# Moving the gathers, the routing steps and the output transpose to other stages of a fused attention and mixture kernel

## The edit

Only the places of work in the engines' programs change, and with them three waits. In the last attention block the first tile's gather moves from units 2 to 4 to units 6 to 8, the second tile's from 8 to 10 to 10 to 12, and norm3 of a tile runs in one piece at the start of unit 9 or 13. In a mixture tile finish of the tile before moves from stage 3 to stage 2 and comes ahead of prepare 1, which is at stage 3; low is at stage 2; the routing steps start at stage 4, some of them ahead of the stage's weighing; the output's statistics, rstd4 and norm4 come one stage earlier.

```diff
--- before.py
+++ after.py
@@ -59,8 +59,7 @@
 
 
 
-PREP_AT = {8: 0, 10: 1, 15: 2}
-NORM_AT = {5: (0, 0), 6: (0, 2), 11: (1, 0), 13: (1, 2)}
+PREP_AT = {9: 0, 11: 1, 15: 2}
 
 TAIL_AT = {0: 0, 1: 1, 4: 2, 7: 3, 8: 4, 9: 5, 10: 6, 11: 7, 12: 8, 13: 9, 14: 10, 15: 11, 16: 12, 18: 13}
 TWO_CBANKS = max(TAIL_AT) // STAGES + 1
@@ -426,6 +425,7 @@
                         pe.wait_ge(moe_loaded, 16 * 7)
                     pe.wait_ge(m_read, 3 * g + 1)
                     pe.wait_ge(xlo_done, g + 1)
+                    after(pe, f_read, g - 1)
                     for t in range(HT):
                         last = nc.tensor.matmul(mbank[:, t * EXPERTS:(t + 1) * EXPERTS], xtt[par][:, t * P:(t + 1) * P], gwt[:],
                                                 start=True, stop=True)
@@ -434,7 +434,6 @@
                         pe.wait_ge(cat_zeroed, 1)
                     pe.wait_ge(cat_done, g + 1)
                     pe.wait_ge(m_read, 3 * g + 2)
-                    after(pe, f_read, g - 1)
                     for t in range(HT):
                         last = nc.tensor.transpose(mbank[:, t * P:(t + 1) * P], cat[:, t, :].bitcast(F32), ident[:])
                 last.then_inc(m_filled, 1)
@@ -522,7 +521,8 @@
 
                 pe.wait_ge(yt_done, g + 1)
                 if g + 2 < MTILES:
-                    pe.wait_ge(m_read, 3 * (g + 2) + 2)
+                    pe.wait_ge(m_read, 3 * (g + 2) + 1)
+                    pe.wait_ge(xlo_done, g + 3)
                 else:
                     pe.wait_ge(m_read, 3 * MTILES)
                 for t in range(HT):
@@ -538,12 +538,12 @@
                         gate_up(g, par, p + 1)
                     elif has_next:
                         gate_up(g + 1, 1 - par, 0)
+                    if has_prev and p == 2:
+                        finish(g - 1)
                     if has_next and p == (1 if has_prev else 2):
                         prepare(g + 1, 1 - par, 0)
-                    if has_next and p == (2 if has_prev else 3):
+                    if has_next and p == 3:
                         prepare(g + 1, 1 - par, 1)
-                    if has_prev and p == 3:
-                        finish(g - 1)
                     if STAGES * g + p in TAIL_AT:
                         stage_c(BLOCKS - 1, *C_ORDER[TAIL_AT[STAGES * g + p]][:3])
                     if STAGES * g + p >= 2:
@@ -674,6 +674,8 @@
 
             def iteration(n, par, has_a, has_c):
                 for u in range(UNITS):
+                    if not has_a and u in (9, 13):
+                        norm3(u // 13, range(HT))
                     if u >= 3 and u % 2 == 1:
                         copy_attention(n, u // 2 - 1)
                     elif u == 1 and has_c:
@@ -692,9 +694,6 @@
                         norm1(n + 1, u - A_T)
                     if not has_a and u in PREP_AT:
                         prepare(0, 0, PREP_AT[u])
-                    if not has_a and u in NORM_AT:
-                        g, t = NORM_AT[u]
-                        norm3(g, range(t, t + 2))
                     if has_c:
                         for kind, half, c, at in C_ORDER:
                             if at == u:
@@ -738,15 +737,15 @@
                         copy_attention(BLOCKS - 1, TILES - 1)
                     if g > 0 or p > 0:
                         hx_high(STAGES * g + p - 1)
-                    prepared = (1, 2, 8) if g > 0 else (2, 3, 8)
+                    if p == 2 and g > 0:
+                        sum_out(g - 1)
+                    prepared = (1 if g > 0 else 2, 3, 8)
                     if g + 1 < MTILES and p in prepared:
                         prepare(g + 1, 1 - par, prepared.index(p))
-                    if p == 1 and g > 0:
-                        sum_out(g - 1)
                     if g + 2 < MTILES and p in (4, 5):
                         norm3(g + 2, range(2 * (p - 4), 2 * (p - 4) + 2))
-                    if g > 0 and p in (7, 8):
-                        norm4(g - 1, range(2 * (p - 7), 2 * (p - 7) + 2))
+                    if g > 0 and p in (6, 7):
+                        norm4(g - 1, range(2 * (p - 6), 2 * (p - 6) + 2))
                     if STAGES * g + p in TAIL_AT:
                         mlp_item(BLOCKS - 1, *C_ORDER[TAIL_AT[STAGES * g + p]][:3])
             hx_high(STAGES * MTILES - 1)
@@ -1000,15 +999,14 @@
 
 
 
-            FIRST = {2: [("gather", 0)], 3: [("gather", 1)], 4: [("gather", 2)], 9: [("low", 0)],
-                     11: [("route", k) for k in range(1, 5)], 12: [("route", k) for k in range(5, 9)],
-                     13: [("end", k) for k in range(4)]}
-            AHEAD = {8: (1, 0), 9: (1, 1), 10: (1, 2), 14: (2, 0), 15: (2, 1)}
-            ROUTING = [[("route", 1), ("route", 2)], [("route", 3), ("route", 4)], [("route", 5), ("route", 6)],
-                       [("route", 7), ("route", 8), ("end", 0), ("end", 1)], [("end", 2), ("end", 3)]]
-            NEXT = {1: [("low", 0)], **{2 + i: what for i, what in enumerate(ROUTING)}}
-            FIRST_NEXT = {2: [("low", 0)], **{3 + i: what for i, what in enumerate(ROUTING)}}
-            LAST = {3: [0], 4: [1], 5: [2]}
+            FIRST = {6: [("gather", 0)], 7: [("gather", 1)], 8: [("gather", 2)], 10: [("low", 0)],
+                     12: [("route", k) for k in range(1, 5)], 13: [("route", k) for k in range(5, 9)],
+                     14: [("end", k) for k in range(4)]}
+            AHEAD = {10: (1, 0), 11: (1, 1), 12: (1, 2), 14: (2, 0), 15: (2, 1)}
+            EARLY = {5: [("route", 3)], 6: [("route", 6)], 7: [("end", 2), ("end", 3)]}
+            NEXT = {2: [("low", 0)], 4: [("route", 1), ("route", 2)], 5: [("route", 4), ("route", 5)],
+                    6: [("route", 7), ("route", 8), ("end", 0), ("end", 1)]}
+            LAST = {2: [0], 3: [1], 4: [2]}
 
             def tail(e):
 
@@ -1161,10 +1159,13 @@
                 par = g % 2
                 for p in range(STAGES):
                     up_mul(g, par, p)
+                    if g + 1 < MTILES:
+                        for what, k in EARLY.get(p, []):
+                            prepare(g + 1, 1 - par, what, k)
                     if p < PAIRS:
                         weigh(g, par, p)
                     if g + 1 < MTILES:
-                        for what, k in (NEXT if g > 0 else FIRST_NEXT).get(p, []):
+                        for what, k in NEXT.get(p, []):
                             prepare(g + 1, 1 - par, what, k)
                     if g > 0:
                         for part in LAST.get(p, []):
@@ -1249,17 +1250,16 @@
                 if n + 1 < BLOCKS:
                     rstd1(n + 1, 0)
                     rstd1(n + 1, 1)
-                else:
-                    rstd3(0)
                 if n > 0:
                     rstd2(n - 1, 1)
+            rstd3(0)
             rstd3(1)
             split_w2()
             for g in range(MTILES):
                 for p in range(STAGES):
                     if p == 1 and g + 2 < MTILES:
                         rstd3(g + 2)
-                    if g > 0 and p == 5:
+                    if g > 0 and p == 4:
                         rstd4(g - 1)
                     if g == 0 and p in (2, 7):
                         rstd2(BLOCKS - 1, p // 7)
```

## What the kernel has to compute

```python
def layer(x, ...):                       # two of them, 4 x 1024 tokens, 128 features, 2 heads of 64
    xl = _ln(x, ln1_g, ln1_b)
    q, k, v = heads(xl @ wq + bq), heads(xl @ wk + bk), heads(xl @ wv + bv)
    q, k = _apply_rotary(q), _apply_rotary(k)
    probs = softmax(einsum('bqhd,bkhd->bhqk', q / sqrt(64), k))
    x = x + einsum('bhqk,bkhd->bqhd', probs, v).reshape(...) @ wo
    hid = _ln(x, ln2_g, ln2_b) @ w1 + b1          # 512 hidden columns
    return x + (hid * sigmoid(1.702 * hid)) @ w2

def moe(x):                              # 16 experts, top 4, inner width 64
    scores = sigmoid(x @ gate_w.T)
    _, idx = top_k(scores + gate_b, 4)
    w = take(scores, idx); w = 2.5 * w / sum(w)
    y = sum over e of comb[:, e] * ((silu(x @ gate_e) * (x @ up_e)) @ w2[e].T)
    return y + (silu(x @ gate_s) * (x @ up_s)) @ w2_s.T

x = layernorm(x + two_layers(x))
x = layernorm(x + moe(x))
```

## Baseline

| | |
|---|---|
| Median of 3 runs | 796.98 us (795.89 to 797.14) |
| The profiled execution's own time | 797.14 us |
| Its span | 795.4 us |
| TensorE matmuls (PE) busy | 742.1 us (93%) |
| VectorE (DVE) busy | 536.9 us (68%) |
| ScalarE (ACT) busy | 543.4 us (68%) |
| GpSimd (POOL) busy | 167.4 us (21%) |

### One profiled run, no edit

How to read it: one execution, slowest core, us unless ns; L and a number is a source line. 1 busy time by engine, 2 the same in 40 slices (tenths; PEclk the granted TensorE clock), 3 DMA queues, 4 the chain that set the end, 5 groups by cost and what they waited for, 6 DMA issues and landing times.

```text
span 795.4 us, 15415 instructions
## 1 busy us (share of the span) xinstructions
PE 742.1 (93%) x5736; PEld 606.9 (76%) x5736; DVE 536.9 (68%) x1315; ACT 543.4 (68%) x1038; POOL 167.4 (21%) x208
## 2 busy tenths in 40 slices
PE   5499999999999999999899999989988999999995
PEld 2377778877887887788788778868766887778774
DVE  4356576586557658655865765685679778887665
ACT  2376687769768676976768697777836666766653
POOL 1010020010002001000200100020233456665563
PEclk9699999999999999999999999999999999999998
DMA  4905102400600240060024006200000000000000
GB/s 125 280 23 131 30 1 54 107 1 23 146 8 2 54 106 5 20 141 28 2 54 106 2 7 143 92 15 14 15 1 1 1 27 28 16 12 14 15 14 27
DMA packets 19882, 37.60 MB, mean 47 GB/s; under 512 B 3040, under 2 KB 3680, under 8 KB 19680
## 3 DMA queue, kind: packets, MB, share of 16 engines
q1 hardware_dynamic: 19808, 36.61, 17.7%
HBM read 9.34 MB, written 2.10 MB: 14 GB/s over the span
## 4 chain that ended last, share of the span: by engine, by line
PE 69%; DVE 14%; ACT 7%; issue 5%; POOL 2%; DMA 1%; SPq 0%; DVEq 0%; POOLq 0%; ACTq 0%
PE sc L325 10%; PE sc L479 9%; PE mcb L408 7%; PE ob L348 7%; PE tb L337 6%; PE ob L337 5%; PE tb L348 5%; PE mcb L402 5%; DVE x L817 3%; PE mab L369 3%; ACT prob L583 2%; DVE nmax L761 2%; PE ob L519 2%; PE ob L516 2%; PE ob L517 2%
## 5 line engine op out<-in xcount | busy, mean ns | idle before, releaser
L761 DVE TENSOR_REDUCE nmax<-sc 128x1 f32<-128x1024 f32 x128 | 156.4, 1222 | 137.9 <-PE sc L325 137.6
L325 PE MATMUL sc<-kst,qst 128*128 128x512 f32 x512 | 152.5, 420 | 9.5 <-DMA qst<-parts 9.5
L583 ACT ACTIVATE prob<-sc,nmax 128x1024 f32<-128x1024 f32 x128 | 144.5, 1129 | 18.7 <-DVE nmax L761 18.7
L575 ACT COPY pt<-ob 128x512 f32<-128x512 f32 x128 | 76.2, 595 | 55.3 <-PE ob L337 55.1
L325 PEld LDWEIGHTS sc<-kst,qst 128*128 128x128 f32 x512 | 88.4, 193 | 21.4 <-DMA qst<-parts 9.7
L1204 POOL TENSOR_SCALAR ve<-mv 128x4 f32<-128x4 f32 x32 | 10.1, 317 | 444.2 <-DVE mv L830 372.6
L575 ACT COPY pt<-tb 128x512 f32<-128x512 f32 x128 | 75.9, 593 | 18.0 <-PE tb L337 18.0
L337 PE MATMUL tb<-ident,prob 128*128 128x128 f32 x512 | 80.6, 280 | 3.6 <-ACT prob L583 2.0
L337 PE MATMUL ob<-ident,prob 128*128 128x128 f32 x512 | 79.4, 278 | 1.6 <-ACT prob L583 1.2
L479 PE MATMUL sc<-kst,qst 128*128 128x512 f32 x256 | 80.0, 394 | 0.0
L1235 POOL TENSOR_TENSOR qst<-pt,qst 128x512 fp32r<-128x512 f32 x47 | 61.9, 1321 | 60.9 <-ACT qst L726 60.9
(11 more groups left out here) (153 smaller groups left out, 1328.3 us busy)
## 6 DMA issues: line engine op xcount, KB each, us to landing
qst<-parts SPq DMA_DIRECT2D x64, 256.0 KB, 4.7
kst<-parts SPq DMA_DIRECT2D x64, 128.0 KB, 2.3
xn<-x_in SPq DMA_DIRECT2D x8, 256.0 KB, 2.7
out<-pt SPq DMA_DIRECT2D x8, 256.0 KB, 2.0
x<-x_in SPq DMA_DIRECT2D x3, 512.0 KB, 5.7
cw<-c_w SPq DMA_DIRECT2D x2, 515.0 KB, 5.0
tab<-tables SPq DMA_DIRECT2D x1, 1024.0 KB, 7.8
tab<-moe_w SPq DMA_DIRECT2D x2, 512.0 KB, 5.4
```

The lines of the kernel that those rows point to most:

```text
L325: last = nc.tensor.matmul(sc[h][:, kh * HALF:(kh + 1) * HALF], qst[par][h][:, low, qt * P:(qt + 1) * P], kst[par][h][:, kh * HALF:(kh + 1) ...
L575: nc.scalar.copy(ptile(n, u // HEADS)[:, h, 4 * fill:4 * fill + 4, :], pvbank(k)[:].rearrange("p (k c) -> p k c", c=P)).then_inc(pv_draine ...
L583: nc.scalar.activation(prob[h][:], sc[h][:], ACT.Exp, bias=nmax[:, u % 4:u % 4 + 1], accum_out=rowsum[:, par, u:u + 1]).then_inc(exp_done, 1)
L761: nc.vector.tensor_reduce(nmax[:, u % 4:u % 4 + 1], sc[h][:], AX.X, ALU.max, negate=True).then_inc(max_done, 1)
```

## Expected

TensorE was taken to bound the kernel, so only waits count: 797.0 + 9.6 - 2.2 - 2.0 - 0.8 = 801.6 us, put at 800.5 us as the attention block and tile 0 may give more; range 795.0 to 804.5 us.

## On the chip

The edit cost 1.4% of the run time.

The changed kernel takes 808.5 us (806.95 to 808.76), the kernel before 796.87 us on the same chip: ratio 1.0144, interval 1.0127 to 1.0162, so 1.4% slower. The forecast was 800.5 us, 795.0 to 804.5. The profiled execution took 807.13 us and its span, from first to last instruction, is 805.3 us; before it was 795.4.

A forecast was written before the change was run, and what follows sets the result against it.

The forecast's parts named there:

- first loss: Finish transpose at stage 2 waits for VectorE's low read: new TensorE wait of 1.6 us in tiles 1 to 6, 9.6 us lost.
- its sum: Whole kernel: 797.0 + 9.6 - 2.2 - 2.0 - 0.8 = 801.6 us, put at 800.5 us.
- The direction, slower: Whole kernel: slower by over 0.2%, chance 0.62; within 0.2%, 0.14; faster by over 0.2%, 0.24.
- The step that failed: Routing steps in the mixture tiles: no loss charged, only a 0.8 us gain in tile 0.
- The waits for GpSimd: Four mixture tiles: TensorE's waits of about 0.5 us for GpSimd's low part go, 2.2 us gained.
- The attention block: Last attention block: later gathers ease the wait behind VectorE, about 2 us gained; ScalarE's normalisation load gains little.
- Tile 0: First mixture tile: first routing steps leave the path to the second normalisation, 0.8 us gained of a 1.5 us wait.

## Afterwards

### Why the prediction was right in its first loss and wrong in its sum

**Main cause, as forecast.** Most of the loss is that TensorE, when it comes to the output transpose at stage 2, waits for VectorE to read the shared PSUM bank for the low part of the next input, a read the change put behind that stage's product and weighing. The prediction read 1.6 us a tile, 9.6 us in all, from the kernel before; the changed kernel waits 1.50 us in a steady tile and 9.5 us in all. With that read alone put back one stage the changed kernel took 801.9 us instead of 808.5: 6.6 us. The rest of the 9.5 did not come back as time, because 3.3 us of waits for ScalarE's copy of the output sum, which the change also put a stage later, are next in line (0.7 us of them were there before the change). The direction, slower, was right for this reason.

**The step that failed: nothing was charged for the routing.** The prediction treated the packing of the expert routing into stages 4 to 7 as free except for a gain in the first tile. It brings 4.2 us of waits in front of the transpose of the expert weights, 0.84 us in a steady tile. With the routing steps alone moved in the kernel before, 4.8 us of these waits came up, so the transposes and the gate scores need not move for them. That kernel took 797.76 us against 797.25, though, as the same move ended 2.2 us of waits for GpSimd and 1.2 us of waits for VectorE's weighing: in waits 4.8 - 2.2 - 1.2 = 1.4 us lost. In the changed kernel the 4.2 us come about beside GpSimd: three VectorE steps of the routing on 128x64, the chosen scores (wsel), the weights (comb) and the scores with their bias (biased), now run beside GpSimd's 1.3 us subtraction and last 0.86, 0.83 and 0.60 us instead of 0.22, 0.23 and 0.37. With the subtraction cut to 64 of its 512 columns all three took 0.22 us, the waits for the expert weights were gone, and the changed kernel took 802.2 us instead of 808.5. The Trainium skill, "SBUF — State Buffer", section "Who interferes with whom", states that a VectorE instruction with two SBUF inputs contends with a GpSimd instruction that reads SBUF, and that the later one is blocked for the whole of the other. By that rule wsel and comb, which both began behind their subtraction, end only after it, and the trace agrees: they end at 719.54 and 720.88 us, the subtractions at 719.45 and 720.79.

**The waits for GpSimd.** The prediction took 2.2 us off for TensorE's waits for the low part that GpSimd subtracts, as the output's statistics and their inverse root move a stage up. Those waits are gone. Moving the routing alone also removed them, so the changed statistics were not shown to be what did it.

**The attention block, forecast at 2.0 us gained, gave nothing.** Its edits alone in the kernel before took 797.06 us against 796.27, ratio 1.0003 with an interval of 0.9993 to 1.0012. The wait behind VectorE shrank from 1.8 to 1.1 us, but 2.6 us of waits came from ScalarE, where four normalisations in one piece of 1.68 us stand ahead of the copy that frees a PSUM bank, and 1.1 us from a later gelu; all waits of the block together went from 5.5 to 6.2 us. The prediction said of ScalarE only that the normalisations stay ahead of its idle stretch and gain little; it did not ask what stands behind them.

**Tile 0, forecast at 0.8 us gained in front of the second normalisation.** The first routing steps were to leave the path to that normalisation. Two of them, 0.6 us of VectorE's time, did, but the wait is 1.5 us in both kernels: the four normalisations took 2.76 us before and 3.05 after, and in both they ended 0.6 us behind the second of two GpSimd subtractions (597.30 and 596.70 us before, 596.33 and 595.74 after). With the subtraction cut to 64 columns they took 1.21 us and the wait was gone. The gain came at another place, by luck: TensorE's waits for VectorE's weighings fell from 2.8 to 1.4 us, above all one of 1.52 us in tile 0, and they fell to 1.6 us with the routing alone moved.

**The sum.** Forecast were 9.6 - 2.2 - 2.0 - 0.8 = 4.6 us lost, put at 3.5 as the block and tile 0 might give more. Measured were 11.6 us in the medians and 9.9 in the spans of the profiled executions. From 574 us on TensorE's waits grew from 8.6 to 18.7 us: 9.5 more in front of the output transpose and 4.2 in front of the transpose of the expert weights, less 2.2 for GpSimd and 1.4 for the weighings. These 10.1 us of waits stand beside 10.9 us of time, by which the stretch from the first input transpose of the mixture tiles to the end grew (206.37 to 217.23 us). So the terms that failed are the routing's 4.2 us, put at nothing, and the attention block's 2.0 us, a gain that did not come. In a steady tile the two causes add up: the change made it 2.09 us longer (23.38 to 25.47). VectorE's read put back one stage took off 1.13 us (25.47 to 24.34), and the short subtraction 1.06 us (24.39 us, the mean of the four tiles from 671.08 to 768.65, against 25.45 from 671.00 to 772.81). Each was measured alone, and the two were not put in one kernel. The short subtraction removes a collision that the kernel before has in tile 0 as well, so its 6.3 us are not all the change's doing; it was not tried in the kernel before.

### What to carry to other kernels

When a shared buffer's order changes, trace the chain behind the new wait from the last event that did not move; here that gave 1.6 us against 1.50 measured. When small VectorE steps move, look at what GpSimd does at their new place before taking their old durations: steps of 0.22 us became 0.85. And in a saturated stretch, moving work to another unit of the same engine can gain nothing, as here, where what stood behind it on ScalarE could not wait.

### What was unexpected of the hardware

- A VectorE step with both inputs in SBUF, 128x64 (wsel and comb of the routing), took 0.22 us with GpSimd's subtraction out of the way and up to 1.05 us on average beside it (1.3 us). Products of 128x512 with one input in PSUM kept their 0.68 us in the same stretch.
- Casts and scaled copies within SBUF took longer beside it as well: the 128x64 cast of the expert weights took 0.685 us with the routing alone moved and 1.19 us once in tile 0, against 0.18 us; four 128x128 normalisations took 3.07 us beside two subtractions, 1.79 beside one, and 1.11 with it cut to 64 columns. Four others of tile 0 went from 3.05 to 1.21 us by that cut. The Trainium skill, "SBUF — State Buffer", section "Who interferes with whom", names copy, cast and tensor_scalar among the operations that can take the port pair shared with GpSimd; for tensor_scalar this pair of runs agrees, while the cast was seen only beside GpSimd and not with it shortened.
- Moving the two last routing steps, which write the expert weights, ahead of one product of 0.68 us won 0.5 us in each steady tile and brought a wait of 2.3 us once, in tile 0. Right behind that wait TensorE's granted clock stood at 0.50, its 1.2 GHz level, from 617.5 to 620.5 us, and tile 0 lost some 1.3 us more than the wait.
- The same wait does not always bring the lower clock: a wait of 1.94 us in front of an output transpose was followed by a granted clock of 1.00 in the changed kernel, and by 0.50 from 621.5 to 624.5 us in the one with the short subtraction.
